# One block for cross-attention and self-attention, a hand-drawn memory map, and self-attention's scores computed transposed

## The diff under test

1. Cross-attention and self-attention become functions that return one program per engine; one block runs both, and the tail of the first is interleaved by hand with the head of the second.
2. All tiles of the two stages are placed at written offsets; tiles of the second stage take the place of tiles of the first. PSUM banks are shared (`turn`, `proj`, `core`).
3. The six first projections of self-attention (`project(0, 0, 0, [n])`) are put between the values, the norm and the output projection of cross-attention's last groups; the rotation and splits of the weights move ahead on DVE and ACT.
4. Self-attention's scores come out with keys on the partitions, all four heads in one matmul, and DVE transposes them before the maximum.
5. `xt_hi` and `xt_lo` are stored group by group; the first round of cross-attention is interleaved more finely.

```diff
         def scores(i):
             pe.wait_ge(proj_out, before(i) + 5)
-            at_least(pe, shifted, i)
+            at_least(pe, s_turned, i)
             for t in range(GT):
-                for h in range(GQ):
                     for j in range(BPT):
                         cols = slice(t * P + j * SEQ, t * P + (j + 1) * SEQ)
-                        to = (t * GQ + h) * SEQ
-                        mm = pe.matmul(score[j * SEQ:(j + 1) * SEQ, to:to + SEQ], qt[:, h, cols], kt[:, cols],
+                        to = score[j * SEQ:(j + 1) * SEQ, t * GQ * SEQ:(t + 1) * GQ * SEQ]
+                        mm = pe.matmul(to.rearrange("k (h q) -> k h q", h=GQ), kt[:, cols], qt[:, :, cols],
                                            start=True, stop=True)
...
         def shift(i):
             dve.wait_ge(s_full, i + 1)
-            dve.tensor_reduce(row_max[:, :], scores, AX_X, ALU.max).then_inc(s_max, 1)
+            dve.transpose(prob[:, :], score[:, :]).then_inc(s_turned, 1)
+            dve.wait_ge(s_turned, i + 1)
+            dve.tensor_reduce(row_max[:, :], per_row, AX_X, ALU.max).then_inc(s_max, 1)
...
# TensorE, the end of cross-attention
-            round_(NG - 2, more=False)
-            values(NG - 1)
-            turn_norm2(NG - 2, last=True)
-            project_out(NG - 1, NQKV * NG)
-            turn_norm2(NG - 1, last=True)
+        project_qk(NG - 1)
+        values(NG - 2, (0, 1))
+        turn_norm2(NG - 3, last=True)
+        values(NG - 2, (2, 3))
+        project_v(NG - 1)
+        scores(NG - 1, [0])
+        project_out(NG - 2, NQKV * NG, [0])
+        scores(NG - 1, [1])
+        project_out(NG - 2, NQKV * NG, [1])
+        pe.wait_ge(y_added, GT * (NG - 2) + 1)
+        project(0, 0, 0, [0])
+        pe.wait_ge(y_added, GT * (NG - 2) + 2)
+        project(0, 0, 0, [1])
+        values(NG - 1, (0, 1))
+        turn_norm2(NG - 2, last=True)
+        values(NG - 1, (2, 3))
+        project(0, 0, 0, [2])
+        project_out(NG - 1, NQKV * NG, bank_free=bank_free)
+        pe.wait_ge(y_added, GT * (NG - 1) + 1)
+        project(0, 0, 0, [3])
+        pe.wait_ge(t2_lo, T2_FIRST + GT * (NG - 2) + 1)
+        turn_values(0)
+        pe.wait_ge(y_added, GT * (NG - 1) + 2)
+        project(0, 0, 0, [4])
+        turn_norm2(NG - 1, last=True, tiles=[0], crossed=True)
+        project(0, 0, 0, [5])
+        pe.wait_ge(v_out, 1)
+        turn_norm2(NG - 1, last=True, tiles=[1], crossed=True)
+        first_scores(0)
+        steps()
...
# VectorE, the same stretch
+        split_head(0, range(0, 4))
+        shift(NG - 1)
+        split_head(0, range(4, 6))
             residual(NG - 2, [0])
             sum_rows(NG - 1)
             residual(NG - 2, [1])
             normalise_rows(NG - 1)
-            norm2(NG - 2)
-            outputs_low(NG - 1)
+        moments(NG - 2, y_added, stats2, mv2, var2, ln2_stat, ln2_var)
+        copy_qk(0, [0])
+        normalise(NG - 2, mv2, rstd2, xn2, ln2_rstd, None, ln2_out, 0)
+        outputs_low(NG - 1, (0, 1))
             norm2_low(NG - 2)
-            prepare_next(dve)
-            residual(NG - 1)
-            norm2(NG - 1)
-            norm2_low(NG - 1)
+        outputs_low(NG - 1, (2, 3))
+        copy_qk(0, [1])
+        residual(NG - 1, crossed=True)
+        moments(NG - 1, y_added, stats2, mv2, var2, ln2_stat, ln2_var)
+        copy_qk(0, [2])
+        normalise(NG - 1, mv2, rstd2, xn2, ln2_rstd, None, ln2_out, 0)
+        copy_qk(0, [3])
+        norm2_low(NG - 1, [0], crossed=True)
+        copy_qk(0, [4])
+        norm2_low(NG - 1, [1], crossed=True)
+        first_shift(0)
+        first_normalise(0)
+        steps()
```

More of the change, by code:

```diff
@@ L63, in cross_attention @@
     T2_FIRST = GT * 2
[L64 to L119, removed]
-                for j in range(BPT):
[L122 to L165, removed]
@@ new lines, in cross_attention @@
+    rstd1, rstd2 = place("xa_rstd1", [P, GT], at="small", skip=64), place("xa_rstd2", [P, GT], at="small", skip=72)
+    row_max, row_sum, row_inv = (place("xa_" + n, [P, NBH], at="small", skip=80 + k * NBH) for k, n in enumerate(("row_max", "row_sum", "row_inv")))
+    turn, proj = mem["turn"], mem["proj"]
+    core = mem["core"][:, :, :].rearrange("p i (a s) -> p i a s", a=2)
+    x_in0, x_in = sem("x_in0"), sem("x_in")
+    wq_in = [sem(f"wq_in{m}") for m in range(KC)]
+    wkv_in, wo_in, lat_in = sem("wkv_in"), sem("wo_in"), sem("lat_in")
@@ new lines, in group, with sync, latents @@
+    def group(xt, g, c):
+        return xt[:, bass.ds(g, 1), c, :].rearrange("p o n -> p (o n)")
+    def sync(sp):
+        def latents(g):
+            for j in range(BPT):
+                first = g * (GT * BPT) + j
+                for t in range(GT):
+                    sp.dma_start(lat[SEQ * j:SEQ * j + SEQ, t, :],
+                                 ctx_dram[bass.ds(first + t * BPT, 1), 0:SEQ, :].rearrange("b s d -> (b s) d")
+                                 ).then_inc(lat_in, 16)
+        sp.dma_start(x_sb[:, 0:GT, :], x_tiles[:, 0:GT, :]).then_inc(x_in0, 16)
+        sp.dma_start(mem["consts"][:, :], consts).then_inc(const_in, 16)
+        latents(0)
+        sp.dma_start(x_sb[:, GT:NT, :], x_tiles[:, GT:NT, :]).then_inc(x_in, 16)
+        sp.dma_start(wo_raw[:, :, :], w_out.rearrange("(c p) n -> p c n", p=P)).then_inc(wo_in, 16)
+        with sp.Fori(1, NG) as g:
+            sp.wait_ge(t1_full, 3 * g)
+            latents(g)
+        sp.wait_ge(w_lo, KC + 2)
+        load_next(sp)
+        following["sync"](sp)
@@ L182, in turn_norm2 @@
[L182 to L191, removed]
@@ L272, in round_ @@
-            def round_(g, more=True):
-                project_qk(g + 1)
-                values(g)
-                if more:
-                    turn_norm1(g + 2)
-                project_v(g + 1)
-                if not isinstance(g, int) or g > 0:
-                    turn_norm2(g - 1, last=not more)
-                scores(g + 1)
-                if more:
-                    turn_latents(g + 2)
-                project_out(g, NQKV * (g + 2))
-            pe.wait_ge(const_in, 16)
-            turn_norm1(0)
@@ new lines, in values @@
+                        for i in range(XHC):
+                            h = c * XHC + i
+                            of = (t * KC + c) * SEQ
+                            to = (c * GT + t) * SEQ
+                            mm = pe.matmul(core[i * XHD:(i + 1) * XHD, j, 1, to:to + SEQ],
+                                           v[rows, t, h * XHD:(h + 1) * XHD], probt[rows, i, of:of + SEQ],
+                                           start=True, stop=True)
+                mm.then_inc(o_full, 1)
@@ new lines, in project_out @@
+        def project_out(g, qkv_seen, tiles=range(GT), bank_free=None):
+            pe.wait_ge(w_lo, KC + 2)
+            pe.wait_ge(o_lo, BPT * (g + 1))
+            for t in tiles:
+                pe.wait_ge(qkv_out, qkv_seen + t - 1)
+                at_least(pe, y_added, GT * (g - 1) + t + 1)
+                if bank_free is not None:
+                    bank_free(t)
+                rows = slice(t * P, (t + 1) * P)
+                for c in range(KC):
+                    mm = split_product(proj[:, t if bank_free is None else 1 - t, :], ot_hi[:, c, rows], ot_lo[:, c, rows],
+                                       wo_hi[:, c, :], wo_lo[:, c, :], c == 0, c == KC - 1)
+                mm.then_inc(y_full, 1)
@@ new lines, in round_, with first_round @@
+        def round_(g):
+            project_qk(g + 1)
+            values(g)
+            turn_norm1(g + 2)
+            project_v(g + 1)
+            if not isinstance(g, int) or g > 0:
+                turn_norm2(g - 1)
+            scores(g + 1)
+            turn_latents(g + 2)
+            project_out(g, NQKV * (g + 2))
+        def first_round():
+            project_qk(1)
+            values(0, (0, 1))
+            turn_norm1(2)
+            values(0, (2, 3))
+            project_v(1)
+            scores(1, [0])
+            turn_latents(2)
+            project_out(0, 2 * NQKV, [0])
+            scores(1, [1])
+            project_out(0, 2 * NQKV, [1])
@@ new lines, in tensor @@
+        pe.wait_ge(const_in, 16)
+        turn_norm1(0)
+        turn_latents(0)
+        project_qk(0)
+        turn_norm1(1)
+        project_v(0)
+        turn_latents(1)
+        scores(0)
+        first_round()
+        with pe.Fori(1, NG - 2) as g:
+            round_(g)
+        project_qk(NG - 1)
[5 more added lines that the diff above has]
+        project_out(NG - 2, NQKV * NG, [0])
@@ new lines, in self_attention @@
+    wo_hi, wo_lo = (place("sa_wo_" + n, [P, GQ, D], F32R, at="wo_" + n) for n in ("hi", "lo"))
+    qt, kt = place("sa_qt", [P, GQ, GN], at="heads"), place("sa_kt", [P, GN], at="norm1")
+    vt = place("sa_vt", [P, GN], at="norm1", skip=GN)
+    v = place("sa_v", [P, GT, HD], at="v")
+    prob, probt = place("sa_prob", [P, NROW * SEQ], at="prob"), place("sa_probt", [P, NROW * SEQ], at="probt")
```

(160 more changed lines are left out.)

1109 lines of the change are left out of this document (523 added, 586 removed).

## The program it belongs to

```python
x = x + xattn(layernorm(x), ctx_512, Wq, Wkv_expand, Wout)   # 16 heads of 32, causal
x = x + attn(layernorm(x), Wq, Wk, Wv, Wo)                   # 16 heads of 128, 4 key/value heads
x = x + ffn(layernorm(x), router, experts)                   # top 2 of 8 experts

# attn, for each sequence of 32 tokens
q = (x @ Wq) * cos + rotate_half(x @ Wq) * cos               # the same for k
scores = einsum('bhnd,bhmd->bhnm', q, k) * HD ** -0.5
out = einsum('bhnm,bhmd->bhnd', softmax(scores), v) @ Wo
```

## Where the time went without the edit

| | |
|---|---|
| time, median of 3 runs | 1149.4 us (1147.4 to 1151.62) |
| the profiled execution: its time, its span | 1153.16 us, 1151.4 us |
| mean granted TensorE clock | 0.955 |
| PE busy | 1059.7 us (92%) |
| DVE busy | 628.5 us (55%) |
| ACT busy | 315.7 us (27%) |
| cross-attention, about | 0 to 236 us |
| self-attention, about | 237 to 740 us |

### Profiler output for the unedited kernel

How to read it: one execution, slowest core, us unless ns; L and a number is a source line. 1 busy time by engine, 2 the same in 40 slices (tenths; PEclk the granted TensorE clock), 3 DMA queues, 4 the chain that set the end, 5 groups by cost and what they waited for, 6 DMA issues and landing times. The chain is left out here.

```text
span 1151.4 us, 27742 instructions
## 1 busy us (share of the span) xinstructions
PE 1059.7 (92%) x11208; PEld 860.2 (75%) x11209; DVE 628.5 (55%) x1147; ACT 315.7 (27%) x522; POOL 138.1 (12%) x172
## 2 busy tenths in 40 slices
PE   5789998779999999999999999884999999999993
PEld 5678987668887888878888887643778778778882
DVE  4568885635354434544454445686564665664541
ACT  4233343112121111211021111141443444344331
POOL 0000000000000000000000000011233333333331
PEclk9789998789999999999999999995999999999998
DMA  7000020000100011001100011281554554653432
GB/s 251 7 7 10 5 96 2 2 2 29 32 35 1 2 56 38 2 2 56 38 1 1 2 38 38 88 309 57 151 123 102 156 137 93 163 160 60 92 56 37
DMA packets 45132, 72.88 MB, mean 63 GB/s; under 512 B 6400, under 2 KB 14720, under 8 KB 45056
## 3 DMA queue, kind: packets, MB, share of 16 engines
q1 hardware_dynamic: 28544, 43.53, 11.3%
q0 software_dynamic: 7920, 18.76, 8.9%
q10 hardware_dynamic: 8592, 9.44, 2.6%
HBM read 53.56 MB, written 18.16 MB: 62 GB/s over the span
## 5 line engine op out<-in xcount | busy, mean ns | idle before, releaser
L658 PE MATMUL sa_proj<-xt_hi,sa_wq_hi 128*128 128x512 f32 x256 | 102.7, 401 | 0.0
L660 PE MATMUL sa_proj<-xt_hi,sa_wq_lo 128*128 128x512 f32 x256 | 101.3, 396 | 0.0
L659 PE MATMUL sa_proj<-xt_lo,sa_wq_hi 128*128 128x512 f32 x256 | 101.2, 395 | 0.0
L658 PE MATMUL sa_proj<-sa_wo_hi,sa_ot_hi 128*128 128x512 f32 x240 | 98.2, 409 | 0.0
L660 PE MATMUL sa_proj<-sa_wo_hi,sa_ot_lo 128*128 128x512 f32 x240 | 94.9, 395 | 0.0
L838 DVE TENSOR_TENSOR sa_qt<-sa_proj,consts 128x512 f32<-128x512 f32 x64 | 44.0, 688 | 92.6 <-PE sa_proj L660 92.6
L659 PE MATMUL sa_proj<-sa_wo_lo,sa_ot_hi 128*128 128x512 f32 x240 | 93.9, 391 | 0.0
L846 DVE TENSOR_TENSOR x<-sa_proj,x 128x512 f32<-128x512 f32 x64 | 43.7, 682 | 80.8 <-PE sa_proj L660 80.8
L1649 DVE TENSOR_TENSOR moe_at_lo<-moe_turn,moe_at_hi 128x512 fp32r<-128x512 f32 x35 | 24.1, 687 | 83.6 <-ACT moe_at_hi L1404 83.6
L653 POOL TENSOR_TENSOR rstd<-var,rsqrt_power 128x4 f32<-128x4 f32 x3 | 3.4, 1117 | 502.4 <-DVE var L886 502.4
L1191 POOL DMA_INDIRECT out_dram<-moe_y,moe_place_to x35 | 56.8, 1624 | 30.1 <-POOL moe_place_to L1188 30.1
(11 more groups left out here) (246 smaller groups left out, 2406.7 us busy)
## 6 DMA issues: line engine op xcount, KB each, us to landing
moe_gu_raw<-experts_dram SPq DMA_DIRECT2D x32, 512.0 KB, 4.1
moe_dn_raw<-experts_dram SPq DMA_DIRECT2D x16, 512.0 KB, 5.5
out_dram<-x SPq DMA_DIRECT2D x4, 1024.0 KB, 4.8
x<-x_dram SPq DMA_DIRECT2D x1, 3584.0 KB, 14.4
raw<-aq_dram ACTq DMA_DIRECT2D x3, 1024.0 KB, 5.1
raw<-ao_dram ACTq DMA_DIRECT2D x3, 1024.0 KB, 5.8
xn_dram<-x SPq DMA_DIRECT2D x3, 1024.0 KB, 12.5
raw<-xq_dram ACTq DMA_DIRECT2D x4, 256.0 KB, 5.7
```

Of the source, the lines that this page charges most:

```text
L658: pe.matmul(out, lhs_hi, rhs_hi, start=first, stop=False)
L659: pe.matmul(out, lhs_hi, rhs_lo, start=False, stop=False)
L660: return pe.matmul(out, lhs_lo, rhs_hi, start=False, stop=last)
```

## Measured

Faster: a run takes 2.7% less time than it did.

The changed kernel takes 1117.2 us (median of 4 runs, 1116.26 to 1119.23); the kernel before took 1150.51 us on the same chip. The ratio is 0.9727, 95% interval 0.9706 to 0.9747: 33 us faster, twice what was forecast and outside the range given.

The account below looks back on a forecast made before the run. The prediction took TensorE to be starved at the seam of the attention stages and to set the time in self-attention's steady steps. Sum: 1149.4 - 12 - 3 - 1.5 + 0.7 = about 1133 us, 1124 to 1142 in 8 of 10 cases.

Parts of the forecast that it names:

- the seam gets about 12 us shorter: Between the attention stages: 14.7 us idle and 8 us lost to half-rate matmuls shrink to some 8 and 4 us.
- fewer, wider score products, 3 us: Self-attention's steady steps: score products of 128 instead of 32 columns save 0.2 us in each of 16 steps, 3 us.
- the extra transpose costs 0.7 us in the last step: Self-attention: the added DVE transpose hides under output projections, except in the last step, where PE waits for DVE: plus 0.7 us.
- 1.5 us in the first round: Cross-attention's first round: interleaving it more finely may give 1.5 us.
- I had said that PE sets the time: Self-attention's steady steps: PE sets the time there; the gain counted was 3 us, from the scores.
- The danger that I had named: Mixed DVE and ACT queues stall PE at hand-overs; transpose delays residuals 0.7 us in 16 steps: about 1154 us; slower: 0.03.

## Looking back

### Why the prediction was wrong, and what the time went into

The change made the kernel 33 us faster (1150.5 to 1117.2 us); 16 were forecast, with a range down to 1124. The direction was right and TensorE's idle time at the seam was the right place, but the seam's gain was put at 12 us and was about 20, and a gain of 6.7 us in the steady steps was not in the sum at all.

**The main cause: TensorE has few holes left where cross-attention passes into self-attention, and runs there at a higher granted clock.** From the last cross-attention query product to the first self-attention scores PE does the same 937 records; that took 71.5 us before (17.2 idle, mean clock 0.76) and takes 50.7 us now (4.7 idle, 0.93). Another kernel with the old order took 69.5 us there and three others with the new order 49.4 to 51.9 us, so the gain is clear of the spread. A ladder of kernels divides the 20.8 us (the seam from one profile each, the kernel's time a median):

| order of work in the seam | length, us | idle | busy | clock | kernel, us |
|---|---|---|---|---|---|
| before | 71.5 | 17.2 | 54.3 | 0.76 | 1150 |
| one block, weight splits early, new memory map, else the old order in the seam | 63.1 | 14.7 | 48.4 | 0.84 | 1132.8 |
| and values, scores and outputs of the last full round interleaved | 61.4 | 14.8 | 46.6 | 0.89 | 1131.2 |
| and the six projections spread (the changed kernel) | 50.7 | 4.7 | 46.0 | 0.93 | 1117.2 |

Spreading the projections takes 10.7 us off, 10.1 of it idle time: with the projections alone put back behind the last norm the kernel took 1131.2 us, and PE again waited 7.3 us for the transposed softmax and 4.1 us for the norm. The second row of the table, with all else of the change but the finer last round, gains 8.4 us on the first: the wait of 3.24 us for the split weights is gone, and 5.9 us are busy time, the same matmuls at a higher mean clock. This is the least firm of the three gains. It holds the single block, the early splits and the new memory map together, so what raised the clock in it stays open, and two profiles with the old order differ by 2 us in this stretch (71.5 and 69.5).

**Step "the seam gets about 12 us shorter": the step that failed, in both of its terms.** It started from 14.7 us idle and 8 us lost to slow clock, and left 8 us and 4 us of them; that makes 10.7 us, not 12. Idle time fell from 17.2 to 4.7 us, 12.5 us where 6.7 were counted. Busy time fell by 8.3 us (54.3 to 46.0) where 4 were counted for the clock; some 0.4 us of it is the closer spacing of 72 products told below. With the old scores put back alone the same work took 43.4 us at a granted clock of 1.00, so the kernel before had lost about 11 us to the clock, not 8. The idle time was mis-sized because the forecast filled only the waits for the norm and for the split weights and took the one for the softmax as bound to stay. The first two projections fill that one too: the changed kernel's last values start without a wait, and with the projections put back they wait 7.3 us. What stays is 2.65 us ahead of the first projection, for the DVE residual that frees its PSUM bank; none of the other hand-overs cost more than 0.4 us, and each projection is 2.7 us of work. The 14.7 us were also counted in a window of 50 us from 200 us on; the stretch that the change touches is 71.5 us long, and began with a hole of 1.97 us in a burst of small products that lay outside that window.

**Step "fewer, wider score products, 3 us": right.** With the old scores put back alone the self-attention steps took 449.8 instead of 447.0 us, so 2.8 us.

**Step "the extra transpose costs 0.7 us in the last step": wrong, it costs nothing.** PE's wait for the last softmax is 3.23 us with and without it: DVE waits for an output product between two parts of that chain, and the transpose falls into that slack (the wait is 1.54 us before, 0.75 us after). In the steps ahead of it it is hidden as forecast.

**Step "1.5 us in the first round": not shown.** The changed kernel reached the seam 3.0 us earlier than the kernel before, but a kernel with the old order reached it just as early (183.0 against 183.8 us). From the last query product of the first group of tiles to that of the fourth, a stretch that begins with the changed round, six kernels with the new order took 74.0 to 74.8 us and two with the old one 75.2 and 78.9 us: some gain is likely, its size is not settled.

**The term that was missing altogether: in the steady steps, where I had said that PE sets the time, PE's own rate changed.** The products that read xt are 227.1 instead of 233.3 ns apart, 72 in each of 15 steps, 6.7 us. It is the memory map: moving xt_hi and xt_lo by 32 bytes, and with them the tiles behind by 64, with the order of work untouched, brought 233.3 ns back and made the steps 6.2 us longer (453.2 against 447.0 us, kernel 1123.3 us). It is neither the new row order of xt (old order at the new address: 446.5 us) nor the smaller number of instructions (with the old scores, and so 4352 instead of 2816 records in the steps, still 227 ns). Together with the 2.8 us of the scores and the 0.9 us of the output products this makes 10.4 of the 10.6 us of the steps. The forecast had nothing on it; that it fell on the helpful side was luck.

Which property of the addresses decides is open. Byte offsets of xt_hi and of the query weights it is multiplied with, as the built kernels have them:

| kernel | xt_hi | query weights | distance modulo 128 | apart, ns |
|---|---|---|---|---|
| before | 50496 | 146784 | 32 | 233.3 |
| before, xt 32 bytes higher | 50528 | 146848 | 64 | 233.2 |
| changed | 81248 | 146784 | 0 | 227.1 |
| changed, xt 32 bytes higher | 81280 | 146848 | 32 | 233.3 |

The start of xt modulo 64 fails as an explanation (32 is slow in the second row and fast in the third). Nor is it the exact distance of 65536 bytes between xt_hi and the query weights in the third row: in the same kernel the key weights lie 81920 and the value weights 83968 bytes behind xt_hi, and their products are 227 ns apart too. Equal residues modulo 128 of the two operands would fit all of these, and so might other rules; none was tried by itself. What the placement does also depends on the product: the 256-column query products of cross-attention are 120 ns apart in the changed kernel and 117 ns in the two kernels of the first and last row.

The danger that I had named, that mixed in-order queues and late residuals bring the time to 1154 us, did not come: in the steps PE is busy 446.84 of 447.00 us. Its one stated cost, 16 x 0.7 us, would have given about 1145 us in any case; nothing was put down for the rest.

What the clock costs is plain behind the 2.17 us hole at 200 us of the kernel before: there the output products are 0.43 us apart at a granted clock of 0.50, and 0.23 us apart once it is 1.00 (start:end, length, busy us and count of PE, PEld, DVE, ACT, POOL, PEclk, DMA share, GB/s):

```profile
202.30:207.00 4.70, 4.70 (x63) 3.83 (x64) 3.67 (x3) 0.07 (x1) 0.00 (x0) 0.50 0.01 3
210.00:211.40 1.40, 1.37 (x6) 0.77 (x5) 0.40 (x1) 0.00 (x0) 0.00 (x0) 1.00 0.00 0
```

The page "TensorE: Matmul & The Clock Gate" of the Trainium skill, section "What's actually happening", says that the throttled state is the default and that activity releases it, at 1.2 and 2.4 GHz. The trace agrees: the granted clock was 1.00 up to the hole at 190.9 us, 0.50 behind it, and 1.00 again after more work. In its section "Back-to-back issue gap" the same page of the Trainium skill gives about 216 ns from start to start for 512 columns at full clock for a single matmul in isolation, and about 131 ns for a stream of pairs of weight load and matmul. Here, with a weight load for each product, the rows show 227 and 233 ns, and the measurement decides.

### What to carry to other kernels

Where one stage drains and the next fills, look for work of the next that depends only on finished data and cut it into pieces about as long as one wait of the matmul engine: six pieces of 2.7 us took out 10 us of idle time here. Do not write off a wait because its chain is on another engine: the wait is what gets filled, not the chain. Value the holes of a stretch twice, as idle time and as the slow clock of the matmuls around them (11 us here), but keep the two apart: the six pieces themselves gave 10.1 us of idle time and 0.6 us of clock. Take the stretch from event to event with a count of its records, not from a round window. And compare the start-to-start distance of unchanged matmuls after any change of memory layout: 6 ns on each of a thousand products is as much as a well planned schedule brings.

### What the runs showed of the hardware

- The rate of matmuls with a weight load each depends on where the operands lie in SBUF: with 512 columns 227 or 233 ns apart, by a shift of 32 bytes. The same shift took 256-column ones from 120 to 117 ns, the other way.
- Bursts of 256 records (128 products of 32 x 32) stop after some 200 of them for about 2 us with "issue" as the releaser (218 and then 38 in the kernel before). Cut into two of 128 records with other matmuls between, the holes are 0 to 1.0 us. With the projections not spread, that cut left the idle total as it was (14.7 and 14.8 us), as the engine then waited longer for DVE. In the kernel before, a transfer of 16 KB on the queue that the profile calls "instruction" starts at 190.39, 199.58 and 216.51 us, 0.5 to 0.7 us ahead of each of the three holes of its seam (from 190.9, 200.1 and 217.2 us). That points to the supply of instructions, but others of these transfers have no hole behind them, and no kernel tried it by itself.
- Sixteen score products of 128 columns, four side by side in the array's column groups, take 1.08 us; the 64 of 32 columns took 1.30 us. The streamed columns are the same, and the matmuls and the weight loads are both a quarter as many; which of the two saves the time was not tried.
- A stretch that the change hardly touches, behind the last self-attention scores, took 434.2 to 437.7 us in eight profiles; a difference of 3 us in the whole kernel therefore needs the windows to be placed.
